# Attention kernel on 8 cores: values, queries and projections spread over a unit's steps, LN2's sums moved to GpSimd

**Profiler page.** One profiled execution on the slowest core, in us unless ns is written; L12 is line 12 of the kernel. 1 busy time (PEld: TensorE's weight loads), 2 busy tenths in 40 slices (PEclk: granted clock), 3 DMA queues, 4 the chain that ended last, 5 costly groups with the idle time before them and its releaser, 6 DMA issues.

```text
span 840.6 us, 14059 instructions; the slowest of 8 cores (838.0 to 840.6 us)
## 1 busy us (share of the span) xinstructions
PE 813.9 (97%) x4688; PEld 380.5 (45%) x4742; DVE 318.0 (38%) x405; ACT 332.5 (40%) x387; POOL 100.7 (12%) x153
## 2 busy tenths in 40 slices
PE   7799999999999999999999999999999999999998
PEld 3333335445545545444444444444444444444444
DVE  2645565545764665752222112222111222112222
ACT  2467889998998996231111110000111111110000
POOL 8000001310420332032010100000301010000000
PEclk9999999999999999999999999999999999999999
DMA  8999940000000003078222311000843131001223
GB/s 120 165 209 186 266 130 12 2 2 2 1 2 2 2 1 51 1 99 132 46 43 34 49 28 25 1 1 1 124 78 51 25 51 26 1 1 51 102 106 142
DMA packets 18880, 49.79 MB, mean 59 GB/s; under 512 B 1792, under 2 KB 2432, under 8 KB 17792
## 3 DMA queue, kind: packets, MB, share of 16 engines
q0 software_dynamic: 13824, 32.12, 24.6%
q1 hardware_dynamic: 4992, 16.78, 5.5%
HBM read 72.61 MB, written 8.39 MB: 96 GB/s over the span
## 4 chain that ended last, share of the span: by engine, by line
PE 93%; DMA 3%; issue 2%; ACT 1%; POOL 1%; DVE 0%; ACTq 0%; DVEq 0%; POOLq 0%
PE pm L718 19%; PE pu L379 14%; PE ps L641 13%; PE ps L646 13%; PE ps L355 8%; PE pu L646 7%; PE pu L641 7%; PE pm L418 4%; DMA xr<-wq 3%; PE pm L407 2%; ACT att L747 1%; PE pm L303 1%; PE pm L428 1%; PE pm L342 1%; PE pm L448 1%
## 5 line engine op out<-in xcount | busy, mean ns | idle before, releaser
L747 ACT ACTIVATE att<-ps 128x1024 bf16<-128x1024 f32 x256 | 250.3, 1028 | 40.5 <-PE ps L355 36.6
L718 PE MATMUL pm<-hid,att 128*128 128x512 bf16 x742 | 162.8, 379 | 0.7
L379 PE MATMUL pu<-att,kvt 64*128 64x512 bf16 x1024 | 156.5, 376 | 0.0
L778 ACT ACTIVATE kva<-ps 128x512 bf16<-128x512 f32 x64 | 38.0, 596 | 246.0 <-PE ps L641 246.0
L355 PE MATMUL ps<-att,kva 64*128 64x512 bf16 x512 | 108.8, 378 | 10.3 <-ACT att L747 3.2
L718 PEld LDWEIGHTS pm<-hid,att 128*128 128x128 bf16 x756 | 74.0, 98 | 89.2
L993 DVE SCALAR_TENSOR_TENSOR hid<-ps,kva 128x512 bf16<-128x512 f32 x64 | 44.1, 691 | 158.8 <-PE ps L646 158.8
L1033 DVE TENSOR_TENSOR xr<-pm,xr 128x512 f32<-128x512 f32 x63 | 43.6, 692 | 119.6 <-PE pm L718 119.6
L379 PEld LDWEIGHTS pu<-att,kvt 64*128 64x128 bf16 x1024 | 59.1, 93 | 44.7 <-issue 26.2
L355 PEld LDWEIGHTS ps<-att,kva 64*128 64x128 bf16 x512 | 31.6, 93 | 66.7 <-issue 52.1
L646 PE MATMUL ps<-xh,wat 128*128 128x512 bf16 x248 | 59.9, 379 | 0.4
(11 more groups left out here) (119 smaller groups left out, 694.2 us busy)
## 6 DMA issues: line engine op xcount, KB each, us to landing
xr<-x SPq DMA_DIRECT2D x4, 2048.0 KB, 14.3
out<-xr SPq DMA_DIRECT2D x7, 1024.0 KB, 4.5
att<-wd POOLq DMA_DIRECT2D x24, 256.0 KB, 12.2
xh<-x POOLq DMA_DIRECT2D x4, 1024.0 KB, 22.3
xr<-wq POOLq DMA_DIRECT2D x8, 512.0 KB, 40.3
hid<-wo POOLq DMA_DIRECT2D x8, 512.0 KB, 68.6
wgu<-wg POOLq DMA_DIRECT2D x12, 256.0 KB, 3.9
wgu<-wu POOLq DMA_DIRECT2D x12, 256.0 KB, 4.6
```

The lines of the kernel that those rows point to most:

```text
L379: m = e.matmul((UA, UB)[hd], kvt[ROWS[r], kc * 192 + hd * 64:kc * 192 + hd * 64 + 128], PT[s % NP][ROWS[r], hd * 512:(hd + 1) * 512], star ...
L718: m = e.matmul((M0, M1)[i % 2], WD[:, c * 1024 + o * 128:c * 1024 + (o + 1) * 128], hid_at(c, tb), start=(c == 0), stop=(c == NHALF - 1))
L747: e.activation(PT[s % NP], PS[s % 2], AF.Exp, scale=SC_ATTN).then_inc(a_exp, 1)
L778: e.activation(SILU[n % 4], GU[n % 3][0], AF.Silu, scale=INV127).then_inc(a_silu, 1)
```

**Timings so far.**

| what | value |
|---|---|
| time, median of 3 runs | 841.65 us (841.50 to 842.22) |
| the profiled execution's own time | 842.16 us |
| its span on the slowest core | 840.6 us (838.0 to 840.6 over the cores) |
| TensorE (PE) busy | 813.9 us, 97% |
| ScalarE (ACT) busy | 332.5 us, 40% |
| VectorE (DVE) busy | 318.0 us, 38% |
| GpSimd (POOL) busy | 100.7 us, 12% |
| exponentials (line 747) | 256, from 36.1 us to 326 us |
| granted TensorE clock | 0.996 to 1.0 on all cores |

**Task.**

```python
x = x + attn(layernorm(x))          # x: 8 x 2048 x 1024, f32
x = x + ffn(layernorm(x))

def attn(x):                        # 8 heads of 256, latent rank 64
    q = (x @ Wq.T).reshape(b, t, 8, 256)
    kv = x @ Wkv_down.T             # 64 wide
    k, v = (kv @ Wk_up.T), (kv @ Wv_up.T)    # each reshaped as q
    a = softmax(einsum('bqhd,bkhd->bhqk', q, k) / 16)
    return einsum('bhqk,bkhd->bqhd', a, v).reshape(b, t, 2048) @ Wo.T

def ffn(x):                         # hidden 3072, weights are int32 / 127
    return (silu(x @ wg.T) * (x @ wu.T)) @ wd.T
```

**Patch.** The values of a unit's first steps are taken in three portions of two and three steps, at steps 5 to 10, where four steps came at once at steps 5 and 6. Queries and projections run side by side in one helper, in portions at steps 0, 3 to 6 and from step 11 or 13 on; queries of a unit now begin at the end of the unit two before it. The mean and mean square no longer go through TensorE chunk by chunk: GpSimd adds the chunks and their squares in f32, and TensorE gets one bf16 sum of each (two half-row matmuls for each sum, and one full-row matmul for each sum of the third block, behind the second gate and up block). VectorE runs residual and queries ahead of the reciprocals. The reciprocal square root and LN2's steps move to later units, and behind the gate and up blocks at the end. Buffers for the sums are taken from `hid`. In the cut diff, old lines of the unit loop are left out.

```diff
@@ -198,15 +203,39 @@
             load_gate_up(0)
             load_gate_up(1)
             for n in range((NTB - 1) * NCH):
                 tb, o = n // NCH, n % NCH
+                done = tb * (NCH - 1) + o
                 e.wait_ge(v_wo, n + 1)
                 e.wait_ge(p_qp, NPAIR * (tb + 1))
                 e.tensor_copy(xh_at(o, tb), xr_at(o, tb)).then_inc(g_xb, 1)
-                e.wait_ge(g_xb, n + 1)
-                if tb > 0:
-                    e.wait_ge(p_sq, NTB + tb)
-                e.tensor_mul(SQ2[:, o * 512:(o + 1) * 512], xh_at(o, tb), xh_at(o, tb)).then_inc(g_sq, 1)
+                if o == 0:
+                    if tb > 0:
+                        e.wait_ge(g_msq, tb)
+                    e.tensor_mul(QSUM, xr_at(o, tb), xr_at(o, tb)).then_inc(g_sq, 1)
+                    continue
+                if o == 1:
+                    if tb > 0:
+                        e.wait_ge(g_mean, tb)
+                    e.tensor_add(XSUM, xr_at(0, tb), xr_at(1, tb)).then_inc(g_xsum, 1)
+                else:
+                    e.wait_ge(g_xsum, done - 1)
+                    e.tensor_add(XSUM, XSUM, xr_at(o, tb)).then_inc(g_xsum, 1)
+                if done > 1:
+                    e.wait_ge(g_qsum, done - 1)
+                e.tensor_mul(QNEW, xr_at(o, tb), xr_at(o, tb)).then_inc(g_sq, 1)
+                e.wait_ge(g_sq, n + 1)
+                e.tensor_add(QSUM, QSUM, QNEW).then_inc(g_qsum, 1)
+                if o == NCH - 1:
+                    e.wait_ge(g_xsum, done)
+                    if tb > 0:
+                        e.wait_ge(p_mean, NTB + tb)
+                    e.tensor_copy(XSUM_BF, XSUM).then_inc(g_mean, 1)
+                    e.wait_ge(g_qsum, done)
+                    if tb > 0:
+                        e.wait_ge(p_sq, NTB + tb)
+                    e.tensor_copy(QSUM_BF, QSUM).then_inc(g_msq, 1)
             e.wait_ge(p_qp, NU)
             load_gate_up(2)
@@ -386,12 +415,15 @@
                 s = u * NKC + h
                 scores(s)
-                if h in (0, 1, 2) and u > 0:
-                    values(s - 4 + h % 2, s - 2 + h % 2, 1 - h % 2)
-                if h in (5, 6):
-                    values(u * NKC, u * NKC + 4, 1 - h % 2)
-                if h > 6:
-                    values(s - 4 + h % 2, s - 2 + h % 2, 1 - h % 2)
+                turn = 1 - h % 2
+                if u > 0 and h < 3 or h > 10:
+                    values(s - 4 + h % 2, s - 2 + h % 2, turn)
+                elif h in (5, 6):
+                    values(u * NKC, u * NKC + 2, turn)
+                elif h in (7, 8):
+                    values(u * NKC + 2, u * NKC + 5, turn)
+                elif h in (9, 10):
+                    values(u * NKC + 5, u * NKC + 8, turn)
             turns = 0
@@ -400,44 +432,46 @@
...
+            def rows_of(M, turn):
+                return ROWS[turn if M is M0 else 1 - turn]
...
-            def mean_rows(tb, c, turn):
-                rows = ROWS[1 - turn]
-                e.wait_ge(g_xb, tb * NCH + c + 1)
-                m = e.matmul(M1, avg[rows, :], xh_at(c, tb)[rows, :],
-                             start=(c == 0 and turn == 0), stop=(c == NCH - 1 and turn == 1))
-                if c == NCH - 1 and turn == 1:
+            def mean_rows(tb, M, turn):
+                rows = rows_of(M, turn)
+                e.wait_ge(g_mean, tb + 1)
+                m = e.matmul(M, avg[rows, :], XSUM_BF[rows, :], start=(turn == 0), stop=(turn == 1))
+                if turn == 1:
                     m.then_inc(p_mean, 1)
                 return m
...
@@ -529,100 +563,101 @@
                             e.wait_ge(v_msb, 3)
                             fold_o(3, h // 15)
+            def queries_beside(u, cs, turn, tb, o, ps):
+                follow()
+                for i in range(max(len(cs), len(ps))):
+                    if turn == 1 and i < len(ps):
+                        m = project_rows(tb, o, ps[i], turn)
+                    if i < len(cs):
+                        m = query_rows(u, cs[i], turn)
+                    if turn == 0 and i < len(ps):
+                        m = project_rows(tb, o, ps[i], turn)
+                return m
             for u in range(NPAIR, NU):
                 tb, p = u // NPAIR - 1, u % NPAIR
                 w = tb * NCH
+                first = 13 if p in (1, 2) else 11
                 for h in range(NKC):
                     turn = 1 - h % 2
                     attend(u, h)
...
+                    if h == 0 and NPAIR < u < NU - 1:
+                        queries_beside(u + 1, (2, 3), turn, tb - (p == 0), 2 * ((u - 1) % NPAIR),
+                                       (2, 3)).then_inc(p_turn, 1)
+                        turns += 1
+                    if h == 0 and u == NU - 1:
+                        follow()
+                        for q in (2, 3):
+                            project_rows(tb, 4, q, turn)
+                            project_rows(tb, 5, q, turn, M0)
+                    if u == NPAIR and 3 <= h <= 8:
+                        if h == 3:
                             e.wait_ge(v_msb, NPAIR)
...
+                            e.wait_ge(v_qp, u + 1)
+                        follow()
+                        for c in ((0, 1, 2), (3, 4, 5), (6, 7))[(h - 3) // 2]:
+                            m = query_rows(u + 1, c, turn, M1)
+                        if h < 8:
                             m.then_inc(p_turn, 1)
                             turns += 1
...
+                    if NPAIR < u < NU - 1 and 3 <= h <= 6:
+                        o = (NCH - 1, 1, 3, 5)[p]
+                        if h == 3:
+                            e.wait_ge(v_wo, w + (0, 1, 3, 5)[p] if p else w - 1)
+                        m = queries_beside(u + 1, (4, 5, 6) if h < 5 else (7,), turn, tb - (p == 0), o,
+                                           (0, 1, 2) if h < 5 else (3,))
+                        if h < 6:
                             m.then_inc(p_turn, 1)
                             turns += 1
...
+                    if u == NU - 1 and 3 <= h <= 6:
+                        if h == 3:
+                            e.wait_ge(v_wo, w + 6)
                         follow()
...
+                        for q in ((0, 1, 2) if h < 5 else (3,)):
+                            if turn == 0:
+                                project_rows(tb, 7, q, turn, M0)
+                                m = project_rows(tb, 6, q, turn)
+                            else:
+                                project_rows(tb, 6, q, turn)
+                                m = project_rows(tb, 7, q, turn, M0)
+                        if h < 6:
                             m.then_inc(p_turn, 1)
                             turns += 1
...
+                    if tb > 0 and p in (1, 2) and h in (9, 10):
+                        if h == 9:
+                            e.wait_ge(v_wo, w + 2 * p)
                         follow()
...
+                        m = mean_rows(tb - 1, M1, turn) if p == 1 else mean_sq_rows(tb - 1, M1, turn)
+                        if h == 9:
+                            m.then_inc(p_turn, 1)
+                            turns += 1
+                    if h == first and u < NU - 1:
+                        e.wait_ge(v_qp, u + 2)
+                        e.wait_ge(v_wo, w + 2 * p)
+                        if p == 1:
+                            e.wait_ge(v_mean, tb)
+                        if p == 2:
+                            e.wait_ge(v_var, NTB + tb)
+                    if h >= first and u < NU - 1:
+                        qs = ((2, 3) if h == 15 else (0, 1) if p in (1, 2) else ((h - 11) // 2,))
+                        if u + 2 < NU:
+                            m = queries_beside(u + 2, qs, turn, tb, 2 * p, qs)
+                        else:
+                            follow()
+                            for q in qs:
+                                if turn == 0:
+                                    project_rows(tb, 5, q, turn, M0)
+                                    m = project_rows(tb, 4, q, turn)
+                                else:
+                                    project_rows(tb, 4, q, turn)
+                                    m = project_rows(tb, 5, q, turn, M0)
                         m.then_inc(p_turn, 1)
                         turns += 1
@@ -659,28 +694,18 @@
                     m.then_inc(p_down, 1)
-            tb = NTB - 2
             values(NSTEP - 4, NSTEP - 2, 1)
-            follow()
-            for c in (2, 3):
-                mean_rows(tb, c, 1)
-                m = mean_sq_rows(tb, c, 1)
-            m.then_inc(p_turn, 1)
-            turns += 1
             values(NSTEP - 2, NSTEP, 0)
-            follow()
-            for c in range(4, NCH):
-                mean_sq_rows(tb, c, 0)
-                m = mean_rows(tb, c, 0)
-            m.then_inc(p_turn, 1)
-            turns += 1
             values(NSTEP - 2, NSTEP, 1)
-            follow()
-            for c in range(4, NCH):
```

(170 more changed lines are left out.)

**Outcome.** Faster: a run takes 1.5% less time than it did.

The changed kernel takes 828.99 us (median; 828.60 to 829.45) beside 841.93 us for the kernel before on the same chip: a ratio of 0.9847, 95% interval 0.983 to 0.9864, so 12.9 us less.

A forecast was written before the change was run, and what follows sets the result against it. The prediction took ScalarE's exponentials and TensorE's heavier steps to share the attention stage's bound. Its sum was 841.65 - 19 - 2 + 1 + 1, about 823 us, range 815 to 832 us.

The forecast's parts named there:

- The way and its mechanism: Attention stage: faster, chance 0.93; four matmul pairs hide under a 0.943 us exponential, five make a step about 1.12 us.
- as forecast (15.8): Attention units after the change: 15.4 us, or about 16.1 with two-pair project steps or a statistics half; taken as 15.8.
- some 19 us over the twelve units: Attention stage: each of twelve units saves 1.6 us, including the statistics taken out of the units; some 19 us.
- about ten pairs from behind the last exponential, 2 us: Behind the attention stage's last exponential: about ten pairs of statistics matmuls go from there, saving 2 us more.
- the first projecting unit gives back about 1 us: First projecting unit of the attention stage: its queries are unpaired, which costs about 1 us.
- The end of the stage has a new wait. I charge 1 us: End of attention: GpSimd's last four chunks, about 4 us each, come ahead of two gate and up loads; 1 us charged.
- The way it might have ended on the other side: Every unit: GpSimd's f32 work slows VectorE, sums and queries late, 2 us each, load 3 us late; about 847; slower 0.04.

**Why the prediction was right.**

Forecast were 823 us (815 to 832) and faster; measured were 828.99 us, 12.9 us less than before where 19 were forecast. The way and its mechanism held; terms of the sum were off in size.

**The main cause.** A step of the attention stage lasts as long as the longer of two things: an exponential (0.9 us) and the matmul pairs that TensorE runs between two pairs of scores, with only two score buffers between the engines. Before, many steps held five pairs of half-row matmuls and took 1.1 to 1.4 us, while others held three and waited for ScalarE. The change spreads them more evenly, most at four pairs or fewer, and units 4 to 15 take 190.7 us where they took 207.1: 15.9 us a unit, as forecast (15.8). With the values alone bunched again, and every matmul kept, the two steps that carry them go from 0.9 to 1.30 us, these units take 5.9 us longer and the kernel takes 836.38 us, 7.4 us more. With the statistics alone moved to GpSimd, on the kernel before, it takes 836.49 us, and its units give 5.1 us of the 16.4. So the larger part, 11.3 us by difference, is not less TensorE work but where the work lies; 5.9 us of it are shown to be the values' new places. What the queries' and projections' new places and VectorE's new order give (16.4 - 5.9 - 5.1 = 5.4 us by difference) was not run alone.

**The sum's terms:**
- "some 19 us over the twelve units": 16.4 us. The price of a unit after was right; the saving was put too high (17.4 - 15.8 us, from a mean over four units, where all twelve had 17.3 us before).
- "about ten pairs from behind the last exponential, 2 us": 2.5 us.
- "the first projecting unit gives back about 1 us", that is, loses 1 us of the gain: it did not; that unit takes 15.85 us, 16.1 before.
- Not in the sum: units 1 to 3 became 1.4 us longer, because their values now come in threes at steps 7 to 10, where folds or queries lie at steps 8 and 10. With their values put back they take 54.6 us instead of 56.0.
- "The end of the stage has a new wait. I charge 1 us": the most undersized term. From the first gate block to the end 4.9 us were lost. GpSimd's last chunks hold back two gate and up loads, and TensorE waits 2.7 and 1.1 us for them. The forecast named this wait. It missed a second chain beneath it. The reciprocal root of LN2 waits 6.5 us for VectorE's variance; before, it waited as long (6.7 us) but ahead of the first SiLU, and now it stands between the second and third. So the third SiLU starts 16.6 us behind the first gate block, where it was 8.7 us. With the loads early alone the kernel takes 828.60 us, no less than can be told: TensorE then waits 2.1 us for VectorE's residual, and on the slowest core runs at half clock for 3.3 us behind it. With the root behind the fourth SiLU and the normalisation later as well, 825.56 us. So the two together account for 3.4 us of the time; the two full-row statistics matmuls, 0.22 us apart, account for about 0.4 us more.

Together these are -16.4 - 2.5 + 1.4 + 4.9 = -12.6 us, beside 12.9 us measured.

**The way it might have ended on the other side** was that GpSimd's f32 work slows VectorE in every unit. (The forecast's 847 us for this is added wrongly: 823 us with twelve times 2 us and 3 us more is 850 us.) It does slow VectorE (below), but not so that TensorE waits: between 112 and 312 us of the changed kernel its only listed wait is 1.8 us for ScalarE. What keeps it so is VectorE's order, which the forecast gave no price. With the reciprocals put back ahead of queries and second residual the kernel takes 861.6 us. TensorE then waits up to 3.9 us for a residual behind 3.4 us of reciprocals, 1.4 us of products and 0.7 us of queries, and its next matmuls run at half clock for about 6 us.

**What to carry to other kernels.**

Where two engines hand work over through two buffers, count the work of each step and not of the stage: the time is near the sum over the steps of the longer engine's time, and moving work from a heavy step to a light one pays though none is removed (here 5.9 us over twelve units). An order on a helper engine (here: what the other engine waits for first, long reciprocals later) can be a condition of such a plan and cost more than the plan gives. At the end of a stage look for the second wait under the first: removing the late loads alone changed nothing, and removing both waits paid.

**What the runs showed of the hardware.**

VectorE and GpSimd slow each other here. VectorE's 64-partition f32 copies, 0.43 and 0.42 us in the mean before, take 0.88 and 1.08 us beside GpSimd's f32 sums (112 to 330 us of the kernel before, then 112 to 318 us of the changed kernel):

```profile
L900 DVE COPY hid<-hid 64x512 f32<-64x512 f32 x12 | 5.1, 429 | 1.1
L901 DVE COPY hid<-hid 64x512 f32<-64x512 f32 x12 | 5.1, 421 | 0.4
```

```profile
L927 DVE COPY hid<-hid 64x512 f32<-64x512 f32 x13 | 14.1, 1083 | 0.4
...
L926 DVE COPY hid<-hid 64x512 f32<-64x512 f32 x13 | 11.4, 877 | 1.3
```

The other way round, a GpSimd add of 1.26 us took 3.31 us, from 309.71 us on, beside VectorE's normalisation, which ran from 309.30 to 311.88 us; the add ended 1.14 us behind it. The Trainium skill, page "SBUF — State Buffer", section "Who interferes with whom", says that a VectorE copy in a two-port mode contends with GpSimd, that a VectorE operation with two SBUF inputs contends with a GpSimd operation that reads SBUF, and that whoever comes second is blocked for the other's whole instruction. The add agrees with it, and the longer copies do not contradict it; in which mode the copies ran no run here shows.

A pause of TensorE of 3.9 us, in the run with the reciprocals first, was followed by 6.0 us at a granted clock of 0.51, the lower of its two levels (1.2 and 2.4 GHz): 0.58 us for a matmul that takes 0.37 us at full clock. In the changed kernel a pause of 2.7 us before the third gate block was not followed by the lower level on the slowest core (1.89 us for the eight matmuls behind it), but on core 3 a pause of 2.2 us in the same place was: 3.55 us for the same eight, at a granted clock of 0.50. So the length of the pause alone did not decide it.

A switch between SiLU and the root's functions cost 1.28 us of ScalarE each way, as the Trainium skill's page "ScalarE activation tables: per-element evaluation and per-set limits", section "What a function is on this engine", has it (1283 ns).
